# New orders for a fused two-layer attention kernel: bias rows in halves, k1's operands earlier, four more warming stages

### What is the reference?

```python
def layer0(tgt, src):                     # tgt 112x256, src 375x256 per core, 16 heads of 16
    x = layernorm(tgt, ln1)               # self attention, causal, padding masked
    q, k, v = heads(x @ sa_wqkv)
    sa = merge(softmax(mask(q @ k.T * scale)) @ v) @ sa_wproj + sa_bproj
    result = tgt + sa
    q2 = heads(layernorm(result, ln2) @ ed_wq)
    k2, v2 = heads(layernorm(src, ln2) @ ed_wkv)
    result += merge(softmax(q2 @ k2.T * scale) @ v2) @ ed_wproj + ed_bproj
    h = relu(layernorm(tgt, ln3) @ ff_w1 + ff_b1)
    return result + h @ ff_w2 + ff_b2

def layer1(x, y):                         # y is the same 375x256 context
    q, k, v = x @ Wq.T + bq, y @ Wk.T + bk, y @ Wv.T + bv      # q1, k1, v1 in the kernel
    s = where(mask == 0, -1e9, q @ k.T)
    return softmax(s) @ v + x
```

### What was edited?

The matmul that spreads the two bias rows over the partitions is split into two tiles of 256 columns, each with an eviction of its own. The padding row is loaded ahead of the columns. `wkT` and `yT` are loaded right behind `wqk`, ahead of `y`, `wv` and `w1`, and the four `k1` matmuls stand behind the bias rows in TensorE's order. There are four more warming stages of two matmuls each: `warm.3` ahead of `x_T`, `warm.4` behind `pad_s`, `warm.5` ahead of `q1`, `warm.6` at the very end. The orders of all engines and the assignment of tiles to banks are new.

```diff
-WARM = (4, 3, 2)
+WARM = (4, 3, 2, 2, 2, 2, 2)
 PE_ORDER = """
-    warm.0 warm.1 cT warm.2 x_T.0 x_T.1 pad_s q.0 k.0 q.1 k.1 sa_s.0 sa_s.1 sa_s.2 sa_s.3 rows_s up.0 up.7
-    up.6 up.2 sa_t.2 v sa_t.3 sa_t.1 sa_t.0 up.4 sa_rT.1 sa_rT.0 sa_v.2 sa_v.0 sa_v.1 sa_v.3 y_T.0 proj.0
-    proj.1 y_T.1 k2.1.0 k2.0.0 v2.2 k2.1.1 r_T.0 r_T.1 k2.0.1 q2.0 up.3 up.5 x_s.0 up.1 k1.1.0 q2.1 v1.0 v2.0
-    x_s.2 k1.1.1 v2.1 x_t.0.3 dn.0 x_t.0.2 x_t.2.1 x_s.1 x_t.2.2 x_t.0.0 x_t.2.0 dn.1 x_t.2.3 dn.2 x_t.1.0
-    x_s.3 x_rT.0 x_t.1.2 x_t.1.3 dn.3 s1_o k1.0.0 x_t.0.1 x_t.1.1 x_t.3.0 x_t.3.1 x_t.3.2 x_t.3.3 x_rT.1
-    res_T x_v.2 x_v.0 x_v.1 x_v.3 proj2.0 proj2.1 k1.0.1 q1.0 q1.1 s1.0 s1.1 v1.1 v1.2 pT.0 pT.1 r2 out.0
-    out.1""".split()
+    warm.0 warm.1 cT warm.2 warm.3 x_T.1 x_T.0 pad_s warm.4 k.0 q.0 q.1 k.1 sa_s.0 sa_s.1 sa_s.2 sa_s.3
+    rows_s.0 rows_s.1 k1.1.0 k1.1.1 k1.0.0 k1.0.1 sa_t.1 sa_t.0 v sa_t.3 sa_t.2 up.6 sa_rT.0 up.1 sa_v.0
+    sa_v.2 sa_v.3 sa_v.1 sa_rT.1 up.4 proj.0 proj.1 y_T.0 y_T.1 up.2 up.7 up.3 up.0 k2.0.0 r_T.0 r_T.1 k2.0.1
+    q2.0 v2.1 x_s.0 up.5 k2.1.0 v2.0 q2.1 dn.0 x_s.1 v2.2 k2.1.1 dn.1 dn.2 x_s.2 x_t.1.0 x_t.0.2 v1.0 x_rT.0
+    x_t.0.0 x_t.0.3 x_t.1.3 dn.3 x_s.3 x_t.0.1 x_t.1.1 x_t.2.2 x_t.2.3 x_t.1.2 x_v.0 x_t.2.1 x_t.3.1 x_t.2.0
+    x_t.3.0 x_t.3.3 res_T x_rT.1 x_t.3.2 x_v.1 x_v.2 x_v.3 proj2.0 proj2.1 s1_o warm.5 q1.0 q1.1 s1.0 s1.1
+    v1.1 v1.2 pT.0 r2 pT.1 out.0 out.1 warm.6""".split()
 
 ACT_ORDER = """
-    x1T.0 x3T.0 sa_m.3 q_e.0 sa_m.2 q_e.1 k_e.1 sa_x.1 sa_x.2 sa_x.3 sa_x.0 v_e sa_te.3 sa_te.1 sa_te.0
-    y_hat.2 sa_rTe.0 up_e.6 rows_e xsT.0 xsT.1 xqT.0 k2_e.0 up_e.5 k2_e.1 up_e.3 x_x.0.1 x_x.0.2 x_x.0.3
-    x_x.0.0 x_x.2.2 x_x.2.1 x_x.2.3 x_x.2.0 k1_e.1 x_x.1.1 x_x.1.2 x_x.1.0 x_x.1.3 x_te.2.2 x_te.1.0 x_te.2.0
-    x_x.3.0 x_te.1.2 x_x.3.1 x_x.3.3 x_x.3.2 x_rb.1 x_te.3.0 pre2 x_rTe.1 q1_e.0 s1_x.0 s1_x.1 pT_e.1""".split()
+    x1T.0 x3T.0 sa_m.2 sa_m.1 sa_m.0 k_e.1 sa_x.1 sa_x.0 sa_x.3 sa_x.2 v_e sa_te.3 sa_te.0 sa_te.2 sa_rTe.0
+    y_hat.2 k1_e.1 sa_rTe.1 xsT.1 up_e.2 xsT.0 up_e.3 up_e.6 up_e.0 xqT.0 up_e.7 k2_e.0 q2_e.0 x_x.0.2
+    x_x.0.3 x_x.0.0 x_x.0.1 up_e.5 x_x.1.0 x_x.1.1 x_x.1.3 x_x.1.2 v2_e.0 x_te.1.0 x_x.2.0 x_x.2.2 x_x.2.3
+    x_x.2.1 x_te.0.3 x_te.0.1 x_x.3.2 x_x.3.1 x_x.3.3 x_x.3.0 x_te.3.1 x_rb.1 x_te.2.3 x_te.3.3 x_te.3.0
+    x_te.3.2 pre2 q1_e.0 s1_x.0 s1_x.1 pT_e.1""".split()
 
 DVE_ORDER = """
-    x_st x_ag x_ep chan x_hat pad_b x1T.1 hide sa_m.0 x3T.1 sa_m.1 k_e.0 sa_mx.1 sa_mx.3 sa_mx.2 sa_u.3
-    up_e.0 sa_mx.0 y_st up_e.7 y_ag sa_sm.3 y_ep sa_te.2 sa_rx.1 sa_rx.0 sa_rb.1 sa_rb.0 y_b y_hat.1 y_hat.0
-    up_e.4 sa_ae.0 sa_rTe.1 sa_ae.1 up_e.2 res r_st r_ag r_ep r_hat v2_e.2 xqT.1 q2_e.0 x_mx.0.1 x_mx.0.2
-    x_mx.0.3 x_mx.0.0 up_e.1 q2_e.1 v2_e.0 x_mx.2.2 x_mx.2.1 x_mx.2.3 v1_e.0 x_mx.2.0 v2_e.1 x_te.0.3
-    x_te.2.1 x_te.0.2 x_mx.1.1 x_mx.1.2 x_te.0.0 x_mx.1.0 x_mx.1.3 x_te.2.3 x_rx.0 x_rb.0 x_mx.3.0 x_mx.3.1
-    x_mx.3.2 x_mx.3.3 res2 x_rTe.0 x_te.0.1 x_rx.1 x_te.1.3 x_te.3.1 x_te.3.2 x_te.1.1 s1_f x_te.3.3 x_ae.0
-    x_ae.1 x2T k1_e.0 q1_e.1 s1_mx v1_e.1 pT_e.0 v1_e.2 r2b l1_r fin""".split()
+    x_st x_ag x_ep x_hat pad_b chan x1T.1 hide sa_m.3 x3T.1 k_e.0 q_e.0 q_e.1 sa_mx.1 sa_mx.0 sa_mx.2
+    rows_e.0 sa_mx.3 sa_u.3 y_st rows_e.1 y_ag sa_rx.0 y_ep sa_rb.0 sa_sm.3 sa_te.1 sa_rx.1 k1_e.0 y_b up_e.1
...
 POOL_ORDER = """
-    x_rs y_rs xb r_rs""".split()
+    x_rs y_rs xb sa_rb.1 r_rs x_rb.0""".split()
 
 LOADS = """
-    x wqk.0 wqk.1 w1 y wv wkv2 wqT wproj wq2 wproj2 mask wkT wvT w2 yT""".split()
+    x wqk.0 wqk.1 wkT yT y wv w1 wproj wkv2 mask wq2 wproj2 w2 wvT wqT""".split()
 
...
...
                     once.wait_ge(emptied[where["cT"]], cleared["cT"])
                     pool.tensor_tensor(bsum[:, :], chan[:, BED, :], chan[:, BF2, :], ALU.add).then_inc(bsum_set, 1)
                     once.wait_ge(loaded["x"], 16)
-                    once.wait_ge(emptied[where["rows_s"]], cleared["rows_s"])
+                    once.wait_ge(emptied[where["rows_s.0"]], cleared["rows_s.0"])
                     pool.tensor_tensor(xb[:, :], x_in[:, :], brow[:, 0, :], ALU.add).then_inc(xb_set, 1)
 
         @block.scalar
...
                 once.wait_ge(filled[where[t]], fills[t])
                 return psum[:, where[t], :]
 
+            act.dma_start(padu[:, :], pad).then_inc(loaded["pad"], 16)
             act.dma_start(col_rows[:, :], cols).then_inc(loaded["cols"], 16)
-            act.dma_start(padu[:, :], pad).then_inc(loaded["pad"], 16)
             act.dma_start(row_in[:, :], rows_d).then_inc(loaded["rows"], 16)
             once.wait_ge(warm_set, 1)
             act.activation(starter[:, :], warm[0:1, 0:1], ACT.Exp)
...
                 kind, *args = s.split(".")
                 n = int(args[0]) if args else 0
                 if kind == "rows_e":
-                    act.copy(brow[:, :, :].rearrange("p n c -> p (n c)"), take("rows_s")[0:T, :])\
-                       .then_inc(emptied[where["rows_s"]], 1)
+                    t = f"rows_s.{n}"
+                    act.copy(brow[:, n, :], take(t)[0:T, 0:C]).then_inc(emptied[where[t]], 1)
                 if kind in ("sa_rb", "x_rb"):
                     rs, rs_set, over, over_set = sa_scale if kind == "sa_rb" else x_scale
                     once.wait_ge(rs_set[n], 1)
...
                 kind, *args = s.split(".")
                 n = int(args[0]) if args else 0
                 if kind == "rows_e":
-                    dve.tensor_copy(brow[:, :, :].rearrange("p n c -> p (n c)"), take("rows_s")[0:T, :])\
-                       .then_inc(emptied[where["rows_s"]], 1)
+                    t = f"rows_s.{n}"
+                    dve.tensor_copy(brow[:, n, :], take(t)[0:T, 0:C]).then_inc(emptied[where[t]], 1)
                 if kind in ("sa_rb", "x_rb"):
                     rs, rs_set, over, over_set = sa_scale if kind == "sa_rb" else x_scale
                     once.wait_ge(rs_set[n], 1)
...
                        .then_inc(emptied[where[t]], 1)
                 if kind == "r2b":
                     t = take("r2")
-                    once.wait_ge(emptied[where["rows_s"]], cleared["rows_s"])
+                    once.wait_ge(emptied[where["rows_s.1"]], cleared["rows_s.1"])
                     dve.tensor_tensor(r2b[:, :], t[0:T, 0:C], brow[:, 1, :], ALU.add).then_inc(emptied[where["r2"]], 1)
                 if kind == "s1_f":
                     once.wait_ge(filled[where["s1"]], fills["s1"] - 1)
...
                     once.wait_ge(ones_set, 2)
                     once.wait_ge(loaded["rows"], 16)
                     t = opened(s)
-                    mm(t[0:T, :], ones_f[:, :], row_in[:, :], start=True, stop=True).then_inc(filled[where[s]], 1)
+                    mm(t[0:T, 0:C], ones_f[:, :], row_in[:, C * n:C * n + C], start=True, stop=True)\
+                        .then_inc(filled[where[s]], 1)
                 if kind == "x_T":
                     once.wait_ge(ident_set, 1)
                     once.wait_ge(x_hat_set, 1)
```

More of the change, by code:

```diff
@@ new lines @@
+DVE_ORDER = """
+    x_st x_ag x_ep x_hat pad_b chan x1T.1 hide sa_m.3 x3T.1 k_e.0 q_e.0 q_e.1 sa_mx.1 sa_mx.0 sa_mx.2
+    rows_e.0 sa_mx.3 sa_u.3 y_st rows_e.1 y_ag sa_rx.0 y_ep sa_rb.0 sa_sm.3 sa_te.1 sa_rx.1 k1_e.0 y_b up_e.1
+    y_hat.1 sa_ae.0 sa_ae.1 y_hat.0 res r_st up_e.4 r_ag r_ep r_hat xqT.1 x_mx.0.2 x_mx.0.3 x_mx.0.0 x_mx.0.1
+    v2_e.1 q2_e.1 x_mx.1.0 x_mx.1.1 x_mx.1.3 x_mx.1.2 v2_e.2 k2_e.1 x_rx.0 x_mx.2.0 x_mx.2.2 x_te.0.2
+    x_mx.2.3 x_mx.2.1 x_te.0.0 x_te.1.3 x_rTe.0 res2 v1_e.0 x_mx.3.2 x_mx.3.1 x_mx.3.3 x_mx.3.0 x_te.1.2
+    x_te.1.1 x_rx.1 x_te.2.0 x_te.2.1 x_te.2.2 x_rTe.1 x_ae.0 x_ae.1 x2T s1_f q1_e.1 s1_mx v1_e.1 pT_e.0
+    v1_e.2 l1_r r2b fin""".split()
```

### What did one profiled run look like?

The page is one execution under the profiler, slowest core; times in us unless marked ns, Lnnn a source line. Parts: engine busy times, 40 slices in busy tenths (PEclk is TensorE's granted clock), DMA queues, the critical chain, the costliest instruction groups (busy, mean ns, idle before and its releaser), DMA issues.

```text
span 58.4 us, 1205 instructions; the slowest of 8 cores (56.2 to 58.4 us)
## 1 busy us (share of the span) xinstructions
PE 53.2 (91%) x437; PEld 38.7 (66%) x437; DVE 36.5 (63%) x105; ACT 29.7 (51%) x99; POOL 4.5 (8%) x17
## 2 busy tenths in 40 slices
PE   1998899997899999999999999999999999999910
PEld 0321599856689677496764886886699987676600
DVE  3545581099998664534946969965969635335630
ACT  0640665359999950336950981995975300216000
POOL 5503000000051313000000000000000000000000
PEclk9999999999999999999999999999999999999998
DMA  0799999999999983000000000000000000000002
GB/s 0 173 125 229 260 311 272 237 343 347 363 283 350 421 311 141 0 0 0 0 0 11 0 0 0 0 0 0 0 0 0 11 0 0 0 0 0 0 0 79
DMA packets 2461, 6.23 MB, mean 107 GB/s; under 512 B 302, under 2 KB 666, under 8 KB 2200
## 3 DMA queue, kind: packets, MB, share of 16 engines
q1 hardware_dynamic: 2410, 6.15, 35.9%
q10 hardware_dynamic: 46, 0.02, 0.1%
HBM read 6.05 MB, written 0.11 MB: 106 GB/s over the span
## 4 chain that ended last, share of the span: by engine, by line
PE 77%; ACT 6%; DMA 5%; DVE 5%; issue 1%; POOL 1%; POOLq 0%
PE psum L772 13%; PE psum L946 9%; PE psum L910 9%; PE psum L924 6%; PE psum L939 6%; DMA x_in<-x 5%; ACT sa_p L420 5%; PE psum L895 5%; PE psum L887 4%; PE psum L958 4%; PE psum L841 3%; PE psum L1008 3%; PE psum L989 3%; PE psum L830 2%; PE psum L967 2%; PE psum L863 2%
## 5 line engine op out<-in xcount | busy, mean ns | idle before, releaser
L472 ACT ACTIVATE x_p<-psum,x_neg 112x375 f32<-112x375 f32 x16 | 9.0, 574 | 4.7 <-DVE x_neg L693 4.5
L693 DVE TENSOR_REDUCE x_neg<-psum 112x1 f32<-112x375 f32 x16 | 7.8, 542 | 2.2 <-PE psum L939 2.2
L946 PEld LDWEIGHTS psum<-identf,x_p 112*125 112x125 f32 x48 | 6.2, 189 | 1.2 <-DVE x_pT L698 0.5
L946 PE MATMUL psum<-identf,x_p 112*125 112x112 f32 x48 | 6.5, 274 | 0.0
L698 DVE COPY x_pT<-psum 125x336 f32<-125x336 f32 x11 | 5.2, 498 | 1.0 <-PE psum L946 1.0
L772 PEld LDWEIGHTS psum<-x3T,w_sb 128*128 128x128 f32 x32 | 4.0, 191 | 1.8 <-issue 0.8
L772 PE MATMUL psum<-x3T,w_sb 128*128 128x112 f32 x32 | 4.7, 283 | 0.3 <-ACT sa_p L420 0.3
L420 ACT ACTIVATE sa_p<-psum,sa_neg 112x112 f32<-112x112 f32 x12 | 4.1, 378 | 1.5 <-DVE sa_neg L620 1.5
L924 PE MATMUL psum<-w_sb,hT 128*112 128x256 f32 x16 | 4.1, 379 | 0.0
L772 PE MATMUL psum<-x1T,wqk_sb 128*128 128x112 f32 x16 | 3.6, 415 | 0.3 <-ACT x1T L392 0.3
L620 DVE TENSOR_REDUCE sa_neg<-psum 112x4 f32<-112x448 f32 x4 | 2.3, 618 | 2.4 <-PE psum L830 2.4
(11 more groups left out here) (146 smaller groups left out, 94.5 us busy)
## 6 DMA issues: line engine op xcount, KB each, us to landing
w_sb<-w SPq DMA_DIRECT2D x2, 1024.0 KB, 11.1
wqk_sb<-wqk SPq DMA_DIRECT2D x2, 256.0 KB, 4.3
wkv_sb<-wkv SPq DMA_DIRECT2D x1, 512.0 KB, 10.1
wproj_sb<-wproj SPq DMA_DIRECT2D x2, 256.0 KB, 10.4
yT_sb<-yT SPq DMA_DIRECT2D x1, 375.0 KB, 13.3
y_in<-y SPq DMA_DIRECT2D x1, 336.0 KB
wv_sb<-wv SPq DMA_DIRECT2D x1, 256.0 KB, 9.8
wqT_sb<-wqT SPq DMA_DIRECT2D x1, 256.0 KB, 10.0
```

The source lines that it names most:

```text
L472: act.activation(x_p[:, n, p, :], psum[0:T, where[t], 0:J], ACT.Exp, bias=x_neg[:, n, p:p + 1], accum_out=x_sum[:, n // 2, h:h + 1]).then_ ...
L693: dve.tensor_reduce(x_neg[:, n, p:p + 1], take(f"x_s.{n}.{p}")[0:T, 0:J], AX.X, ALU.max, negate=True)\
L946: last = tr(t[0:JC, T * j:T * j + T], x_p[:, n, p, JC * j:JC * j + JC], identf[0:T, 0:T])
```

### What were the times without the change?

| | before |
|---|---|
| time, median (lowest to highest) | 60.37 us (60.05 to 60.49) |
| time of the profiled execution | 60.21 us |
| its span, slowest core (core 3) | 58.4 us |
| spans of cores 0 to 7 | 58.2, 56.4, 56.2, 58.4, 56.2, 57.8, 56.3, 56.4 us |
| granted clock of cores 0 to 7 | 0.971, 0.998, 0.990, 0.997, 0.999, 0.960, 0.998, 1.000 |
| TensorE matmuls busy | 53.2 us (91%), 437 |
| VectorE, ScalarE, GpSimd busy | 36.5 us (63%), 29.7 us (51%), 4.5 us (8%) |
| chain that ended last | TensorE 77%, ScalarE 6%, DMA 5%, VectorE 5% |
| HBM read | 6.05 MB |

### Did it help?

Change in run time: +2.3%.

| | before | changed |
|---|---|---|
| time, median (lowest to highest) | 60.43 us (60.05 to 63.93) | 62.03 us (61.53 to 62.53) |
| ratio, 95% interval | | 1.0229 (1.0157 to 1.03) |
| time of the profiled execution | 60.21 us | 62.53 us |
| its span, slowest core | 58.4 us (core 3) | 60.8 us (core 6) |
| spans of cores 0 to 7 | 58.2, 56.4, 56.2, 58.4, 56.2, 57.8, 56.3, 56.4 us | 57.4, 57.1, 59.9, 57.4, 59.6, 59.2, 60.8, 59.3 us |

The change makes the kernel slower by 2.3%.

What follows compares the result with a forecast made beforehand. It took TensorE's work and pace as the bound. For the slowest core, 60.4 - 1.5 + 0.6 + 0.4 = 59.9 us, put at 59.5 us because work no longer meets w1 late; range 58.4 to 61.2 us.

Steps and rivals of the forecast that it cites:

- The columns' transpose starts as before: At TensorE's start, ahead of q and k: left unsaid, with no size given for loading the padding ahead of the columns.
- Unbroken work brings the upper of TensorE's two paces: Before q and k on core 3: sixteen wqk matmuls go from 3.56 to about 2.06 us, 1.5 us less.
- Each added stage around the transposes of x overshoots its hole: In core 3's two holes, 0.25 and 0.27 us: overshoot about 0.6 us each at low pace, 0.2 at upper.
- The wait for w1, 0.92 us on core 2, goes: k1's four matmul pairs move into the softmax's shadow, removing core 2's 0.92 us wait; core 3 only swaps fillers.
- k1's last pair, moved away from the tail, costs 0.4 us elsewhere: At the tail s1_o and a warming stage replace the 0.65 us pair; q1 starts as before, 0.4 us more.
- The way to the other side: One core of eight stays at low pace through q and k: stages 0.6 us each, tail 0.4, time 62.0 us.

### Why was the prediction wrong?

The main cause of the slowdown is the swap of the first two small loads. With the padding ahead of the columns, the columns land late and TensorE stands 0.3 to 2.0 us at their transpose, which stands in its list ahead of q and k, on every core. With that swap alone undone the changed kernel took 59.3 to 59.4 us, 0.988 of the kernel before (0.983 to 0.993); with the swap alone done, the kernel before took at least 61.6 us.

The prediction went through these steps:

- **The columns' transpose starts as before.** This step failed, and it was never said: the prediction put the move of the padding's load at nothing, without a word on it. Measured, the transpose starts 1.63 us later on the slowest core, 5.91 against 4.28 us. That load is 0.1 KB. What it does is push the issue of the columns' 14 KB from 0.74 to 1.29 us, behind the start of wqk's issue at 1.17 us. The chain of waits of before did not show the columns' load, because it was landed when TensorE came to it at 4.28 us; how little slack it had stood in no row. With the padding still first, but the columns issued by SyncE ahead of wqk, the kernel took 59.29 us and nothing waited for them. The Trainium skill says under "DMA: Bandwidth & Descriptors", in the section "Issuing engines are not separate DMA queues", that loads issued by ScalarE and SyncE run on the same 16 DMA engines and interleave. By that rule a small load on ScalarE's queue is not out of the way of a large one on SyncE's, and these runs agree: TensorE waits 1.56 us on core 6 with the columns issued behind wqk, and on no core with them issued ahead of it.
- **Unbroken work brings the upper of TensorE's two paces (2.4 against 1.2 GHz) before q and k: the 3.56 us of their sixteen wqk matmuls on the slowest core become 2.06.** True where the work was unbroken: with the columns first the sixteen wqk matmuls took 2.01 us on all eight cores. In the changed kernel the late columns broke it, and they took 3.28 us on the slowest core and more than 2.01 us on five of the eight. On core 2, a hole of 2.00 us was followed by a fall of the granted clock to 0.50, the lower of the two levels. "TensorE: Matmul & The Clock Gate" in the Trainium skill says in Part 1 that "the default state is throttled, and activity releases the throttle"; the 2.01 us with the holes filled and the fall to 0.50 behind the hole of 2.00 us agree with it.
- **Each added stage around the transposes of x overshoots its hole by 0.2 us at the upper pace and 0.6 us at the lower.** True at the lower pace: with the columns late, the way from their transpose to q and k took 3.49 us with the two stages (slowest core) and 2.34 us without them (one of the cores at the lower pace), 1.15 us for both. With the columns first it was less: q and k start at 6.73 us on the mean of eight cores with the two stages and at 6.54 us without them, 0.2 us for both. The cost is the smaller side: with the columns first and without the two stages the kernel is slower, by 1.8% (1.0064 of the kernel before, against 0.9883 with them): three of its cores then run q and k in 3.0 to 3.7 us, and the slowest core sets the time.
- **The wait for w1, 0.92 us on core 2, goes.** It went, on all cores. What it had cost differed: core 2 kept a granted clock of 1.00 behind its 0.92 us and ended at 56.2 us, core 5 fell to 0.50 behind its 0.92 us and ended at 57.8 us, and on core 0 a wait of 1.30 us was followed by some 3 us at 0.50 and an end at 58.2 us. The prediction looked at core 3 alone, at 58.4 us; with q and k faster but w1 still late, core 0 would have held the time. The reverse was measured: with the columns first and the two added stages around the transposes of x left out, no core waited for w1, q and k were slow on three cores, and the lowest time was 60.19 us, against 59.93 us for the kernel before: no gain.
- **k1's last pair, moved away from the tail, costs 0.4 us elsewhere.** q1 again started 0.65 us after proj2. From the first score matmul to the end it was 48.2 us, against 47.9 us on the old kernel's slowest core and 48.1 us on core 4, which never waited for a DMA either: 0.1 to 0.3 us.

The forecast of 59.5 us is what the change does without the swap, and its terms then hold. Between the slowest cores, core 3 of the kernel before and core 0 of the changed one with the columns first, the way from the first wqk matmul to the first score matmul shrinks from 3.50 to 1.94 us (1.5 us less was forecast), the first wqk matmul comes 0.51 us later (0.6), and the rest takes 0.25 us more (0.4). The sum lacked one term, the late columns, which adds about 2 us (61.5 against 59.4 us). The way to the other side that the prediction named, 62.0 us with q and k at the lower pace on one core, is close to the measured 62.03 us by luck: it has no late load in it, and its two overshoots of 0.6 us stand where 1.63 of the 2.40 us between the slowest cores were the wait at the columns' transpose.

What the two later added warming stages (ahead of q1 and at the very end), the split of the bias rows and the new orders bring by themselves was not tried apart.

The granted clock around the wait for w1 in the kernel before (core 0) and its matmuls; the table's columns are the window, then busy us and count of TensorE, weight loads, VectorE, ScalarE and GpSimd, then the granted clock, DMA share and GB/s:

```profile
10.00:11.00 1.00, 0.16 (x1) 0.00 (x0) 1.00 (x4) 0.96 (x6) 0.00 (x0) 1.00 1.05 205
11.00:12.00 1.00, 0.54 (x4) 0.57 (x5) 0.60 (x2) 1.00 (x8) 0.00 (x0) 0.92 1.07 243
12.00:13.00 1.00, 1.00 (x7) 1.00 (x7) 0.68 (x2) 1.00 (x7) 0.00 (x0) 0.50 1.03 375
13.00:14.00 1.00, 1.00 (x7) 1.00 (x6) 1.00 (x4) 1.00 (x6) 0.00 (x0) 0.50 1.01 375
14.00:15.00 1.00, 1.00 (x6) 1.00 (x6) 1.00 (x6) 0.67 (x4) 0.00 (x0) 0.50 1.01 369
```

The same for core 2 of that kernel, about 2 us behind its wait of 0.92 us, and then for core 5, which had waited as long:

```profile
13.00:14.00 1.00, 1.00 (x8) 0.72 (x6) 1.00 (x6) 1.00 (x7) 0.00 (x0) 1.00 1.04 393
```

```profile
13.00:14.00 1.00, 1.00 (x7) 1.00 (x7) 1.00 (x5) 1.00 (x6) 0.00 (x0) 0.50 1.01 367
```

The same table of core 2 of the changed kernel, in which TensorE stood at the columns' transpose from 4.3 to 6.3 us:

```profile
5.00:6.00 1.00, 0.00 (x0) 0.00 (x0) 0.00 (x0) 0.00 (x0) 0.00 (x0) 1.00 0.94 212
6.00:7.00 1.00, 0.65 (x4) 0.41 (x5) 0.19 (x1) 0.00 (x0) 0.00 (x0) 1.00 0.92 282
7.00:8.00 1.00, 1.00 (x7) 0.56 (x6) 0.33 (x1) 0.24 (x1) 0.00 (x0) 0.81 1.06 320
8.00:9.00 1.00, 1.00 (x4) 0.58 (x5) 0.90 (x4) 1.00 (x4) 0.00 (x0) 0.50 0.97 254
```

On core 0 before and on core 2 of the changed kernel the clock falls to 0.50 not in the hole but behind it, while TensorE is busy again.

### What carries over to other kernels?

When a change reorders loads, price every one of them, the smallest too, by who waits for it first and how long before that it lands; a load that shows no wait may have no slack. Issue the small loads that open the critical path ahead of the first large one, over all issuing queues together. In a kernel bound by TensorE, a hole can be paid twice, once for the wait and once for the pace behind it. Fillers in such holes were worth more than they cost here: with the columns first the kernel took 1.8% more without the two around the transposes of x, and with the columns late 0.9 us more (62.4 against 61.5 us, lowest to lowest). A gain on the slowest core shows only once every other core that ends as late has been helped too.

### What did the runs show of the hardware that was not expected?

- A load of 14 KB issued 0.1 us behind the start of a 512 KB one took 4.49 us to land on core 6, and the wait for it differed from core to core by a factor of six (0.32 to 2.00 us) in one execution.
- The granted clock reads 1.00 from the start of the trace, also where the matmuls run at the lower pace (sixteen in 3.56 us on core 3 before, 2.06 to 2.31 us on its other cores). It still reads 1.00 at 14 to 20 us on the core of the next item. The pace has to be read from the durations.
- At the lower pace a core can stay for long: with the two warming stages around the transposes of x left out and the columns late, k1's eight matmuls on core 5 ran from 14.72 to 20.09 us in an execution of 65.65 us, where 2.79 us are enough at the upper pace.
- Waits of the same length in the same execution had different consequences: behind 0.92 us for w1 in the kernel before, the granted clock stayed at 1.00 on core 2 and fell to 0.50 on core 5.
